# A Flamingo-style block on one core: GpSimd's weight splitting and zeroing placed among the attention's groups

## The chip, the cores and the metric

The kernel runs on one core of a Trainium2 chip. The time is the device time of one execution in microseconds; the profile's span leaves out a little at its two ends. The core has a matrix engine (TensorE, PE in the profile, with its weight loads as PEld), a vector engine (VectorE, DVE), an activation engine (ScalarE, ACT), a general engine (GpSimd, POOL) and a queue of transfers (SyncE, SP). Each engine runs its own list of instructions in order; between engines, and for results of its own that an engine reads again, semaphores keep the order.

## What is computed

Two layers, each a cross attention and a mixture of experts (MoE), over 2 x 512 tokens of width 128 and a context of 2 x 154 tokens. Each of the four sublayers is added to x with a gate:

```
x = x + tanh(g_xattn[0]) * L0_xattn(layernorm(x), ctx)    # 16 heads of 64, layer-normed q and k
x = x + tanh(g_ffn[0])   * L0_ffn(layernorm(x))           # 8 experts, top 2, capacity; silu(x @ w_gate.T) @ w_down[e].T
x = x + tanh(g_xattn[1]) * L1_xattn(ctx, ctx, layernorm(x))   # 16 heads of 8, exp features, softmax
x = x + tanh(g_ffn[1])   * L1_ffn(layernorm(x))           # 8 experts, top 1, gelu
```

## The kernel before

The order of each engine's work is written out by hand, one function an engine, and so are all waits. Tensors are cut into 8 tiles of 128 tokens (`T`; 4 a batch, `TB`) and the 32 pairs of batch and head into 8 groups of four (`GT`; 4 a batch, `NG`).

The first attention runs from about 86 us on over the groups g = 0 to 7. For each group TensorE writes five score tiles of 128x512 to PSUM (four heads, and one of the keys' tails); ScalarE turns each into an exponential twice, as f32 (L538) and as f16 (L541, semaphore `s_eh`); GpSimd subtracts the two and so makes the f16 remainder `el` (L551, `s_el`); TensorE then sums them (L428, which waits for all five remainders of its group) and multiplies both with the values (L443, L446). Beside that VectorE reduces maxima (L563), transposes them (L571), brings queries out of PSUM (L519) and normalises heads (L577 to L585). `attention_pool` calls `beside(g)` behind the five subtractions of a group. In the kernel before, `beside0` does something for g = 3 alone: it scales the output bias (L1331) and adds it to x (L1333).

When the groups are through, TensorE projects the heads of the second batch (L453), after having projected those of the first. VectorE adds the first batch's projection to x and takes its statistics (`residual(0, 0)`: L964, L971, L974), normalises the heads of the last group (L577 to L585), and makes the first batch's layer norm: `ln_variance(1, 0)` (L980), ScalarE's `inverse` (L1412, L1413), three small steps on 128x4 numbers (L953, L954, L955), four tiles of 128x128 with `tensor_scalar` (L987). Two tiny instructions for the biases of the second attention follow (L1110), and then `residual(0, 1)`, which waits for the second batch's projection (`s_wo`). TensorE, behind the projection, transposes the normalised tiles of the first batch (`ln_pe(1, 0)`, L808), makes value features (L1621) and the first half of the router's logits (L829), runs two filling matmuls (L351), transposes the second batch (`ln_pe(1, 1)`, L808) and starts the MoE's hidden layer (L1634, which waits for `s_wg` 1). ScalarE copies the transposed halves out (L816, L818), and `ln_dve` (L822) makes their remainder; `ln_dve(dve, 0)` stands on VectorE between the statistics of the second batch and its scaling. The experts' matmuls (L1676) wait for `s_wg` 2.

GpSimd, behind its last group, splits the MoE's weights: `wgf` (128x256) and `wdf` (128x2048) arrive in f32, and each gets an f16 high part of the scaled weights (L1350), is scaled by 64 in place (L1351), and gets an f16 low part (L1354, in pieces of 512); after each of the two `s_wg` goes up. The high and low parts of `wdf` lie over the queries of tiles 2 and 3 (`wds`), the first over `wgs`. Then it zeroes `kb`, the key blocks of the second attention, which lie over the keys `kT` of the first (L1358, four memsets of 128x1280 f32), zeroes `vcb` (L1360, `s_kz`), sets ones in `va1` and `vcb` (L1361, L1365) and zeroes two tables (L1367, L1368). ScalarE waits for `s_kz` before the second attention's key features. SP issues the loads of `wdf` and `wgf` at the end of the first projections (L904, L905), then the transfers of the maxima of all eight groups (L524), then waits for `s_wg` 2 and issues the loads of the second MoE's first two experts (L916, L917) into the space of `wdf`.

Of the kernel before, what the change touches and what calls it, by code (L numbers as in the profile page):

```python
# [17 lines left out]
ALU = mybir.AluOpType  # L18
ACT = mybir.ActivationFunctionType
AX = mybir.AxisListType  # L20
F32 = mybir.dt.float32
# [12 lines left out]
G = 4  # L34
NG = NH // G
GT = B * NG
# [7 lines left out]
WS = 64.0  # L44
# [12 lines left out]
def build(nc, x_d, out_d, rows_d, ident_d, tri_d, ctx_d, wq_d, wk_d, wv_d, wo_d, cols_d, fmq_d, unused_d,  # L57
          wgate_d, wdown_d, wrouter_d, fcw_d, wr_d, w1_d, b1_d, w2_d, b2_d):
    with ExitStack() as ctx:
        def sb(name, shape, dt=F32):  # L60
            return ctx.enter_context(nc.sbuf_tensor(name, shape, dt))

        def sem(name):
            return ctx.enter_context(nc.semaphore(name))
# [23 lines left out]
        def row(name):  # L88
            a, b = ROW[name]
            return rows[:, a:b]  # L90
# [20 lines left out]
        kT = sb("kT", [P, 2, B, NH, KW], F16)  # L111
# [22 lines left out]
        wgs = sb("wgs", [P, 2, F0], F16)  # L134
# [6 lines left out]
        wdf, wgf = stage[:, 0:2048], stage[:, 2048:2304]  # L141
        fmq = stage[:, 2560:3072].rearrange("p (g j r) -> p g j r", g=NG, j=G)
        fcw = stage[:, 4096:4608].rearrange("p (g n) -> p g n", g=NG)
        wds = qs_flat[:, 4096:8192].rearrange("p (v c n) -> p v c n", v=2, c=2)
# [6 lines left out]
        kb = kT[:].rearrange("p w b h k -> p (w b h k)").bitcast(F32)\  # L151
# [43 lines left out]
        dma = {n: sem("ld_" + n) for n in ("x", "rows", "ident", "tri", "ctx", "wq", "wk", "wv",  # L195
                                           "wo", "small", "wdown", "wgate", "fcw", "fmq")}
        dma_e = [sem(f"ld_expert{r}") for r in range(2)]
        s_wg = sem("ffn0_weights_split")
# [94 lines left out]
        s_qt = sem("queries_transposed")  # L293
# [3 lines left out]
        s_mx = sem("maxima")  # L297
        s_mt = sem("maxima_transposed")
        s_md = [sem(f"maxima_in_stacks{r}") for r in range(2)]
        s_s2 = sem("scores")  # L300
# [19 lines left out]
        for _n in range(NJ):  # L320
            kind, i = JOBS[_n]
# [43 lines left out]
        SL = len(SLOTS)  # L365
# [179 lines left out]
        def attention_pool(pool, beside):  # L545
            for g in range(GT):
                for n, slot in enumerate(SLOTS):
                    pool.wait_ge(s_eh, SL * g + n + 1)
                    if g >= 2:
                        pool.wait_ge(s_pv, 3 * (g - 1))  # L550
                    pool.tensor_tensor(el[:, g % 2, slot, :], e32[:, slot, :], eh[:, g % 2, slot, :],  # L551
                                       ALU.subtract).then_inc(s_el, 1)
                beside(g)
# [715 lines left out]
        def _(pool):  # L1269
# [3 lines left out]
            def cast(dst, src):  # L1273
                return pool.tensor_scalar(dst, src, 1.0, 0.0, ALU.mult, ALU.add)  # L1274
# [29 lines left out]
            for n in range(NJ + 2):  # L1304
                if 0 <= n - 1 < NJ and JOBS[n - 1][0] == "kv":
                    c = JOBS[n - 1][1]
# [4 lines left out]
                if 0 <= n - 2 < NJ and JOBS[n - 2][0] == "q":  # L1311
                    t = JOBS[n - 2][1]
                    pool.wait_ge(s_qh, t + 1)
                    for h in range(0, NH, G):
                        last = pool.tensor_tensor(qs[:, t, h:h + G, 1, 0:HD - 1], qn[:, t % 2, h:h + G, 0:HD - 1],  # L1315
                                                  qs[:, t, h:h + G, 0, 0:HD - 1], ALU.subtract)
                    last.then_inc(s_ql, 1)
                if n in KTJOB:
                    g = KTJOB.index(n)
                    pool.wait_ge(s_kf, g + 1)  # L1320
                    b, h = g // NG, G * (g % NG)
                    pool.wait_ge(s_kh, g + 1)
                    for j in range(0, G, 2):
                        last = pool.tensor_tensor(kT[:, 1, b, h + j:h + j + 2, :], kf[:, g % 2, j:j + 2, :],
                                                  kT[:, 0, b, h + j:h + j + 2, :], ALU.subtract)
                    last.then_inc(s_kl, 1)
            def beside0(g):
                if g == 3:
                    pool.wait_ge(s_tanh, 1)
                    pool.wait_ge(s_xn, T)  # L1330
                    pool.tensor_scalar(obo[:, 0, :], row("bo"), th[:, 0:1], 0.0, ALU.mult, ALU.add).then_inc(s_bo, 1)  # L1331
                    pool.wait_ge(s_bo, 1)
                    pool.tensor_tensor(x[:], x[:], obo[:, 0, :].unsqueeze(1).to_broadcast([P, T, D]),  # L1333
                                       ALU.add).then_inc(s_bo, 1)

            attention_pool(pool, beside0)
            links = [0]

            def link(ins):
                links[0] += 1  # L1340
                ins.then_inc(s_pool, 1)
                pool.wait_ge(s_pool, links[0])


            pool.wait_ge(dma["wgate"], 16)
            pool.wait_ge(dma["wdown"], 16)
            pool.wait_ge(s_qt, 2 * GT)
            wd_hi, wd_lo = (wds[:, w].rearrange("p c n -> p (c n)") for w in range(2))
            for w, hi, lo in ((wgf, wgs[:, 0, :], wgs[:, 1, :]), (wdf, wd_hi, wd_lo)):
                pool.tensor_scalar(hi, w, WS, 0.0, ALU.mult, ALU.add)  # L1350
                link(pool.tensor_scalar(w, w, WS, 0.0, ALU.mult, ALU.add))  # L1351
                step = min(w.shape[-1], 512)
                for a in range(0, w.shape[-1], step):
                    last = pool.tensor_tensor(lo[:, a:a + step], w[:, a:a + step], hi[:, a:a + step], ALU.subtract)  # L1354
                last.then_inc(s_wg, 1)
            pool.wait_ge(s_pv, 3 * GT)
            for i in range(0, GT, 2):
                last = pool.memset(kb[:, i:i + 2].rearrange("p i j k -> p (i j k)"), 0.0)  # L1358
            link(last)
            pool.memset(vcb, 0.0).then_inc(s_kz, 1)  # L1360
            pool.memset(va1[:, :, :, FD:R1], 1.0).then_inc(s_vz, 1)  # L1361
            pool.wait_ge(s_kz, 1)
# [456 lines left out]
```

## Time and profile before

| what | us |
|---|---|
| median of 3 runs | 371.25 |
| the runs | 369.6, 371.25, 373.86 |
| the profiled execution, its own time | 374.12 |
| its span | 372.3 |

The time of the profiled execution is 1.82 us more than its span and lies 2.87 us over the median. In the span TensorE is busy for 84%, VectorE for 68%, ScalarE for 49% and GpSimd for 44%. Busy shares are means over stages with different limits; the stage that the change touches lies between about 93 us and 187 us.

### The profile page before, as it was taken

The numbers are of one execution on the slowest core, as the hardware profiler recorded it, in microseconds if no ns is written. First come the engines' busy times: TensorE is split into PE (matmuls) and PEld (weight loads), VectorE is DVE, ScalarE is ACT, GpSimd is POOL, SyncE is SP. The second block draws the span as 40 slices with busy tenths as digits, with TensorE's granted clock in tenths as the row PEclk, the third lists the DMA queues.
The fourth block names the chain that finished last, engine by engine and source line by source line (L and its number), as shares of the span: only waits on it lengthen the run. The fifth ranks groups of instructions, "written<-read, shape, count | busy, mean of one in ns | idle before, by whom it ended". The sixth has DMA issues, their size and how long they took to land.

```text
span 372.3 us, 5935 instructions
## 1 busy us (share of the span) xinstructions
PE 312.2 (84%) x1987; PEld 159.5 (43%) x1987; DVE 253.3 (68%) x676; ACT 183.3 (49%) x368; POOL 163.3 (44%) x188
## 2 busy tenths in 40 slices
PE   0987997967899999999669999799999898057993
PEld 0433442434344444646544453333335264026881
DVE  5896779497477777438978997546666764405773
ACT  2353864761966666350169621245552712008991
POOL 4632754591855675569800100222233310620665
PEclk9996998755899999999998999699999996569996
DMA  7910000140000000000300000011212100154010
GB/s 235 300 47 0 0 3 0 15 169 2 1 2 2 0 3 0 2 2 3 114 0 2 1 0 3 1 57 57 62 58 70 46 0 2 71 150 107 24 34 5
DMA packets 13742, 15.35 MB, mean 41 GB/s; under 512 B 2944, under 2 KB 10123, under 8 KB 13584
## 3 DMA queue, kind: packets, MB, share of 16 engines
q1 hardware_dynamic: 12848, 13.38, 12.3%
q0 software_dynamic: 864, 1.58, 1.3%
q8 instruction: 17, 0.28, 0.3%
q14 instruction: 13, 0.11, 0.1%
HBM read 13.28 MB, written 4.01 MB: 46 GB/s over the span
## 4 chain that ended last, share of the span: by engine, by line
PE 48%; DVE 21%; issue 10%; POOL 9%; ACT 9%; DMA 2%; POOLq 0%; ACTq 0%; DVEq 0%
PE ps L635 7%; POOL el L551 6%; PE ps L1676 6%; PE ps L1556 4%; DVE e L987 2%; PE ps L622 2%; PE ps L1570 2%; PE ps L1724 2%; PE ps L1738 2%; PE ps L673 2%; PE ps L678 2%; PE ps L453 2%; PE ps L668 2%; PE ps L647 2%; PE ps L351 2%
## 5 line engine op out<-in xcount | busy, mean ns | idle before, releaser
L551 POOL TENSOR_TENSOR el<-e,eh 128x512 f16<-128x512 f32 x40 | 45.5, 1157 | 33.6 <-ACT eh L541 33.6
L764 DVE TENSOR_REDUCE qT<-ps 128x2 f32<-128x308 f32 x64 | 27.4, 470 | 21.6 <-PE ps L635 21.6
L538 ACT ACTIVATE e<-ps 128x512 f32<-128x512 f32 x40 | 24.6, 616 | 29.4 <-PE ps L401 14.9
L1379 POOL TENSOR_TENSOR big<-stage,big 128x512 f16<-128x512 f32 x16 | 18.6, 1182 | 44.1 <-ACT big L1517 44.1
L563 DVE TENSOR_REDUCE mx<-ps 128x2 f16<-128x308 f32 x64 | 27.8, 480 | 8.8 <-PE ps L382 8.3
L635 PE MATMUL ps<-kT,big 64*128 64x308 f32 x128 | 29.1, 486 | 2.3 <-DVE qT L764 2.2
L1395 POOL DMA_INDIRECT out<-work,ids_i x15 | 16.7, 1117 | 24.9 <-DVE work L1265 17.7
L1556 PE MATMUL ps<-stage,ctxT 128*128 128x512 f32 x48 | 24.9, 666 | 1.0 <-DVE work L1079 0.8
L1676 PE MATMUL ps<-big,work 128*128 128x512 f16 x96 | 22.8, 395 | 2.7 <-DVE work L1126 2.7
L541 ACT ACTIVATE eh<-ps 128x512 f16<-128x512 f32 x40 | 24.8, 620 | 0.0
L351 PE MATMUL ps<-ident 128*128 128x512 f16 x36 | 12.9, 487 | 13.7 <-issue 13.6
L1315 POOL TENSOR_TENSOR big<-work,big 128x252 f16<-128x252 f32 x32 | 20.3, 668 | 7.7 <-ACT big L1459 7.7
L396 PE MATMUL ps<-qT,kT 128*128 128x512 f16 x64 | 20.1, 404 | 4.0 <-ACT eh L541 4.0
L635 PEld LDWEIGHTS ps<-kT,big 64*128 64x128 f32 x128 | 12.9, 190 | 24.4 <-DVE qT L764 16.8
L1570 PE MATMUL ps<-ident,work 128*128 128x128 f32 x64 | 16.8, 322 | 6.3 <-POOL work L1274 5.0
L382 PE MATMUL ps<-kT,qT 128*128 128x154 f16 x128 | 17.0, 256 | 5.9 <-ACT qT L517 2.3
L1556 PE MATMUL ps<-stage,el 128*128 128x512 f32 x32 | 19.3, 733 | 0.2 <-DVE vc L1097 0.2
L1433 ACT ACTIVATE work<-ps 128x512 f32<-128x512 f32 x24 | 13.6, 592 | 10.8 <-PE ps L1556 10.8
L734 ACT ACTIVATE big<-ps,fbias,cols 128x512 f32<-128x512 f32 x8 | 6.2, 778 | 24.7 <-PE ps L622 24.7
L1538 ACT ACTIVATE stage<-ps,b1s 128x128 f32<-128x128 f32 x60 | 17.1, 367 | 1.7 <-PE ps L1724 1.6
L1570 PEld LDWEIGHTS ps<-ident,work 128*128 128x128 f32 x64 | 9.9, 155 | 18.7 <-issue 14.3
L816 ACT ACTIVATE e<-ps 128x512 f32<-128x512 f32 x6 | 3.6, 597 | 28.9 <-PE ps L808 28.9
(267 smaller groups left out, 717.9 us busy)
## 6 DMA issues: line engine op xcount, KB each, us to landing
stage<-w_in SPq DMA_DIRECT2D x16, 256.0 KB, 2.9
sorted_tokens<-unused_in SPq DMA_DIRECT2D x1, 1927.5 KB, 13.4
stage<-wdown_in SPq DMA_DIRECT2D x1, 1024.0 KB, 4.7
work<-sorted_tokens SPq DMA_DIRECT2D x3, 258.0 KB, 5.3
work<-sorted_tokens SPq DMA_DIRECT2D x3, 256.0 KB, 3.4
stage<-wk_in SPq DMA_DIRECT2D x1, 512.0 KB, 3.5
pay<-x_in SPq DMA_DIRECT2D x1, 512.0 KB, 7.9
stage<-wv_in SPq DMA_DIRECT2D x1, 512.0 KB, 8.7
```

The costliest lines, as they stand in the source:

```text
L351: pe.matmul(ps[:, bank, :], ident16[:], ident16[:].unsqueeze(1).to_broadcast([P, N // P, P]), start=True, stop=True)
L396: last = pe.matmul(ps[:, s_bank(n), :], kT[:, w, b, h, 0:KA], qT[:, g % 3, slot, :], start=(w == 0), stop=(w == 1))
L538: act.activation(e32[:, slot, :], ps[:, s_bank(i), :], ACT.Exp).then_inc(s_e, 1)
L541: act.activation(eh[:, it % 2, slot, :], ps[:, s_bank(i), :], ACT.Exp).then_inc(s_eh, 1)
L551: pool.tensor_tensor(el[:, g % 2, slot, :], e32[:, slot, :], eh[:, g % 2, slot, :], ALU.subtract).then_inc(s_el, 1)
L563: dve.tensor_reduce(mx0[:, g % 2, 2 * half:2 * half + 2, j], ps[:, half, 0:2 * M].rearrange("p (u m) -> p u m", u=2), AX.X, ALU.max).then_ ...
L635: pe.matmul(ps[:, max_bank(TB * g + t, u), 0:2 * M], qT1[lo:hi, g, t * P:t * P + P], kb[lo:hi, g, 2 * u:2 * u + 2, 0:M], start=True, stop= ...
L764: dve.tensor_reduce(mx1[:, g % 2, t, 2 * u:2 * u + 2], ps[:, max_bank(TB * g + t, u), 0:2 * M].rearrange("p (j m) -> p j m", j=2), AX.X, A ...
L1315: last = pool.tensor_tensor(qs[:, t, h:h + G, 1, 0:HD - 1], qn[:, t % 2, h:h + G, 0:HD - 1], qs[:, t, h:h + G, 0, 0:HD - 1], ALU.subtract)
L1556: pe.matmul(pair(n)[:, half, :], x, w[:, half * 512:half * 512 + 512], start=True, stop=True)\
L1570: last = pe.transpose(ps[:, 6 + j // 2, o:o + w], km[0:w, c, h0 + j].rearrange("p a d -> p (a d)"), ident[0:w, 0:w])
L1676: last = pe.matmul(ps[:, 2 * (t % 2) + u, :], hh0[:, c, a, t * P:(t + 1) * P], wds[:, w, c, u * 512:u * 512 + 512], start=(n == 0), stop=( ...
```

## The change

The splitting is cut up and put into `beside0`. Behind the subtractions of group 0 GpSimd waits for the transfer of `wgf`, scales it in place, casts it to the high part and subtracts the low part (`s_wg` 1). Behind group 1 it waits for the transfer of `wdf` and scales it in place; behind group 2 it waits until the queries of the first batch are transposed (`s_qt`, 2 * NG) and casts the high part; behind groups 4 and 5 it subtracts two pieces of 512 each for the low part (`s_wg` 2 behind the last). Behind group 6 it zeroes both halves (`w`) of the keys of batch 0, behind group 7 those of batch 1; both wait for the scores and maxima of their batch. The high part is now made from the scaled weights. `link` marks an instruction whose end GpSimd waits for: `cast` has it now too. What follows (`s_pv`, `vcb`, `va1`, the tables) stands as before. Nothing is changed on the other engines.

```diff
-            attention_pool(pool, beside0)
+                if g == 0:
+                    pool.wait_ge(dma["wgate"], 16)
+                    scaled(wgf)
+                    link(cast(wgs[:, 0, :], wgf))
+                    pool.tensor_tensor(wgs[:, 1, :], wgf, wgs[:, 0, :], ALU.subtract).then_inc(s_wg, 1)
+                if g == 1:
+                    pool.wait_ge(dma["wdown"], 16)
+                    scaled(wdf)
+                if g == 2:
+                    pool.wait_ge(s_qt, 2 * NG)
+                    link(cast(wd_hi, wdf))
+                if g in (4, 5):
+                    for a in (0, 512):
+                        a += 1024 * (g - 4)
+                        last = pool.tensor_tensor(wd_lo[:, a:a + 512], wdf[:, a:a + 512], wd_hi[:, a:a + 512], ALU.subtract)
+                    if g == 5:
+                        last.then_inc(s_wg, 1)
+                if g == 6:
+                    zeroed(0)
...
-            pool.wait_ge(dma["wgate"], 16)
-            pool.wait_ge(dma["wdown"], 16)
-            pool.wait_ge(s_qt, 2 * GT)
             wd_hi, wd_lo = (wds[:, w].rearrange("p c n -> p (c n)") for w in range(2))
-            for w, hi, lo in ((wgf, wgs[:, 0, :], wgs[:, 1, :]), (wdf, wd_hi, wd_lo)):
-                pool.tensor_scalar(hi, w, WS, 0.0, ALU.mult, ALU.add)
+
+            def scaled(w):
                 link(pool.tensor_scalar(w, w, WS, 0.0, ALU.mult, ALU.add))
-                step = min(w.shape[-1], 512)
-                for a in range(0, w.shape[-1], step):
-                    last = pool.tensor_tensor(lo[:, a:a + step], w[:, a:a + step], hi[:, a:a + step], ALU.subtract)
-                last.then_inc(s_wg, 1)
+
+            def zeroed(b):
+
+                pool.wait_ge(s_s2, SL * NG * (b + 1))
+                pool.wait_ge(s_mx, 2 * G * NG * (b + 1))
+                for w in range(2):
+                    last = pool.memset(kT[:, w, b].rearrange("p h k -> p (h k)").bitcast(F32), 0.0)
+                link(last)
+
+            attention_pool(pool, beside0)
+            zeroed(1)
+
             pool.wait_ge(s_pv, 3 * GT)
-            for i in range(0, GT, 2):
-                last = pool.memset(kb[:, i:i + 2].rearrange("p i j k -> p (i j k)"), 0.0)
-            link(last)
             pool.memset(vcb, 0.0).then_inc(s_kz, 1)
```

## Rows read from the trace of the kernel before

**Rows 1.** Chain that ended last, 86 to 200 us: start, length in us, what

```profile
173.56 0.23 DVE lnv L980
...
174.28 0.61 DVE lnv L953
...
176.04 1.09 DVE lnv L955
...
177.42 5.29 DVE e L987 x3
```

**Rows 2.** Timeline of DVE, 168 to 189 us: start, length in us, instruction, tiles, count

```profile
171.53 0.71 DVE L580 STREAM_TRANSPOSE big<-rs 128x512 f32<-128x512 f32 x1
...
182.89 0.73 DVE L964 SCALAR_TENSOR_TENSOR pay<-ps,th,pay 128x512 f32<-128x512 f32 x1
...
185.05 0.68 DVE L822 TENSOR_TENSOR el<-ps,el 128x512 f16<-128x512 f32 x1
185.66 0.16 DVE L953 TENSOR_TENSOR lnv<-lnv 128x4 f32<-128x4 f32 x1
...
186.25 1.11 DVE L987 TENSOR_SCALAR e<-pay,mv,lnv 128x128 f32<-128x128 f32 x4
...
188.90 0.69 DVE L822 TENSOR_TENSOR el<-ps,el 128x512 f16<-128x512 f32 x1 [1.54 <-ACT el L818]
```

**Rows 3.** Timeline of POOL, 167 to 185 us, the same columns

```profile
167.25 0.41 POOL L1350 TENSOR_SCALAR wgs<-stage 128x256 f16<-128x256 f32 x1
...
168.74 1.90 POOL L1350 TENSOR_SCALAR big<-stage 128x2048 f16<-128x2048 f32 x1
...
172.59 4.51 POOL L1354 TENSOR_TENSOR big<-stage,big 128x512 f16<-128x512 f32 x4
177.04 4.49 POOL L1358 MEMSET kT<- 128x1280 f32 x4
181.59 0.98 POOL L1360 MEMSET vc<- 128x1024 f32 x1
...
184.56 0.53 POOL L1368 MEMSET qT<- 128x512 f32 x1
```

**Rows 4.** Timeline of all engines, 172 to 188 us: TensorE's rows

```profile
172.22 0.38 PE L446 MATMUL ps<-el,vc 128*128 128x512 f16 x1
...
172.44 7.31 PE L453 MATMUL ps<-stage,work 128*128 128x128 f32 x64
...
186.65 1.10 PE L808 MATMUL ps<-ident,e 128*128 128x128 f32 x4 [1.04 <-DVE e L987]
```

**Rows 5.** Windows: us; busy PE, PEld, DVE, ACT, POOL; PEclk; DMA share; GB/s

```profile
180.00:183.00 3.00, 0.74 (x5) 0.51 (x6) 3.00 (x7) 0.00 (x0) 2.94 (x4) 1.00 0.48 159
...
195.00:199.00 4.00, 3.64 (x43) 1.97 (x44) 2.48 (x8) 3.88 (x7) 0.00 (x0) 0.57 0.00 0
```

**Rows 6.** Timeline, 118 to 141 us, around group 3: GpSimd's subtractions, TensorE's sums

```profile
119.56 3.39 POOL L551 TENSOR_TENSOR el<-e,eh 128x512 f16<-128x512 f32 x3 [0.74 <-ACT eh L541]
...
127.25 1.16 POOL L551 TENSOR_TENSOR el<-e,eh 128x512 f16<-128x512 f32 x1 [1.33 <-ACT eh L541]
...
129.93 0.40 PE L428 MATMUL ps<-eh,ones 128*32 128x512 f16 x4
...
130.99 4.53 POOL L551 TENSOR_TENSOR el<-e,eh 128x512 f16<-128x512 f32 x4
...
138.74 3.39 POOL L551 TENSOR_TENSOR el<-e,eh 128x512 f16<-128x512 f32 x3 [0.74 <-ACT eh L541]
```

**Rows 7.** Timeline of all engines, 147 to 160 us, and of POOL: before group 7

```profile
150.33 2.62 SPq L524 DMA_DIRECT2D qT<-mx0T  x4
...
157.56 1.03 PE L396 MATMUL ps<-qT,kT 128*128 128x512 f16 x4
...
159.36 3.39 POOL L551 TENSOR_TENSOR el<-e,eh 128x512 f16<-128x512 f32 x3 [2.85 <-ACT eh L541]
```

**Rows 8.** By tile mx0T: count, shortest/median/longest ns of VectorE's transposes

```profile
L571 DVE STREAM_TRANSPOSE mx0T<-mx x8: 311/312/313, 86.1 to 150.0; 128x128 f16<-128x128 f16 x8
```

## The prediction

> **What bounds the kernel now.** I read the page first. Busy shares say only that TensorE leads; they don't say what a change on GpSimd can bring. So I went to the chain that ended last, cut to the first attention and what follows it. In the attention it names GpSimd's subtraction (L551) often, which would speak against giving GpSimd more to do there; that is tested below. Behind the attention the chain runs on VectorE through the layer norm of the first batch, and there the lengths are odd [rows 1]: three steps on 128x4 numbers (L953 to L955) take 0.61 us and twice 1.09 us, and three of the four tiles of L987 cover 5.29 us. The same code some ten us later, for the second batch, takes 0.16 us for such a step and 1.11 us for four tiles [rows 2]. The work is the same; the company is not. The timeline of GpSimd [rows 3] shows it: from 172.59 four subtractions of 1.13 us run back to back, and the slow steps end where these end (L955 at 177.13, the last subtraction at 177.10). From 177.04 to 181.53 the four memsets of `kb` run, followed at 181.59 by that of `vcb`, and L987 comes through at 182.71. So VectorE is held by GpSimd in these steps. Not every step is: L580, a transpose from SBUF, has its 0.71 us beside a `tensor_scalar` of GpSimd [rows 2, 3], and L964, which reads PSUM, has 0.73 us beside a memset.
>
> What waits for the held steps? `residual(0, 1)` on VectorE stands behind them and starts at 182.89 [rows 2]. What it needs from TensorE, the projection of the second batch, is there at 172.44 + 7.31 = 179.75 [rows 4]. In 180 to 183 us TensorE is busy for 0.74 of 3.00 us [rows 5]: it waits for VectorE. That is the whole prize: 182.89 - 179.77 = 3.12 us (0.02 for the semaphore). Beyond it the projection sets the pace, and the change doesn't touch that.
>
> **Part one: what goes away behind the attention.** Before, GpSimd works without a break from 167.25 to 185.09 (184.56 + 0.53). The split takes 167.25 to 177.10, the `kb` memsets 4.49 us, the rest 181.59 to 185.09, or 3.50 us [rows 3]. After, at 167.28 only the two memsets of batch 1 remain in front, 2 x 1.12 = 2.25 us, until 169.6. They lie beside L964 and the first statistics, which weren't held before either. Then GpSimd waits for the last product with the values, 172.22 + 0.38 = 172.60 [rows 4], and its last 3.50 us run from 172.65 to 176.15.
>
> These meet the layer norm. Bounds from both sides: if nothing is held, L953 starts at 174.28 as before, the three steps take 0.59 us (185.66 to 186.25), the tiles 1.11, L1110 about 0.2 (182.71 to 182.89), and VectorE is ready at 176.2. If the very first step (L980, at 173.56) is held until all of GpSimd's run is over: 176.15 + 0.16 for L980 (as the free L953), 0.49 until L953 (174.28 less 173.79), 0.59, 1.11 and 0.2 make 178.7. Both lie before 179.75, by 3.5 and by 1.0 us, so in both cases the remaining contention costs nothing, and VectorE waits for the projection instead. I take something between, since this run has waits between its short memsets.
>
> Which of VectorE's steps GpSimd holds, the rows say by themselves: L953, with two inputs from SBUF, and L987, a `tensor_scalar` from SBUF to SBUF, but not L580 or L964 [rows 1, 2]. The Trainium skill ("GPSIMD Engine Reference", Key points) states the same line: GpSimd shares its SBUF interfaces with VectorE and contends with VectorE's instructions in a two-port mode and with those that have two SBUF inputs. By that rule the last 3.50 us of GpSimd's work still hold the layer norm after the change, which speaks against a full gain; this is the upper of the two bounds, and by both the sum is the same.
>
> **Part two: what is late next.** At 179.77 `residual(0, 1)` and TensorE's transposes of the first batch (L808) start together. `ln_dve(0)` (L822) is the next thing in VectorE's order. In the second half, transposes and copies need from 186.65 to 188.90, 2.25 us, until L822 starts [rows 2, 4]; now that is 179.77 + 2.25 = 182.02. The statistics path is there first: L822 came 2.16 us after L964's start before, which would be 181.93. So L822 starts at 182.02 instead of 185.05: 3.03 us earlier, 0.09 less than the prize. ScalarE's two steps for the second batch (`inverse`, 0.49 us from L980's end to L953's start) come behind its copies, from about 182.02 to 182.5; L953 of the second batch is due at 182.02 + 0.61 = 182.63. From there on everything follows L953, L987 and L808 as before, now at 186.65 - 3.03 = 183.6. Between 180.87 (179.77 + 1.10) and that lie TensorE's value features, router and filling matmuls, which I take to fit; if they don't, tenths of a us are lost. Nothing after it hangs on an absolute time: `s_wg` and `s_kz` come long before anyone asks. I carry 3.03 us to the end.
>
> **Part three: what is added in the attention.** The instructions are the same in number and size, only their order with `link` is new. Per group, from [rows 3]: behind group 0 a block of three, 167.25 to 168.74, 1.5 us; behind 1 and 2 one of 1.90 us each with about 0.1 for the wait; behind 4 and 5 two subtractions, 2 x 1.13 = 2.3 us each; behind 6 two memsets, 2.25 us. The experiment for this is already in the trace: behind group 3 the bias work sits between 128.41 (127.25 + 1.16) and 130.99, 2.58 us, more than any of the new ones [rows 6]. Group 3 began at 119.56 and group 5 begins at 138.74, 19.18 us or twice 9.59 later, as every pair of groups in the middle of the attention: the subtractions behind the bias work ran as a block of four and the fifth was on time. Its five remainders were done at 128.41, TensorE's sums came at 129.93, so 1.5 us of room are left at the end, 1.33 us idle stand before the fifth, and the insertion could be 2.58 + 1.33 + 1.52 = 5.4 us before TensorE waited. The six new ones are hidden at price 0. If the cover were gone, their 12 us would go straight onto the path. Behind group 6 GpSimd is idle for 2.85 us before 159.36 [rows 7], and 2.25 us fit in whole.
>
> Queues: SP waits for `s_wg` 2, but only behind all transfers of maxima. Their last issue ends at 150.33 + 2.62 = 152.95; `s_wg` 2 now comes at 128.41 + 2 x 9.59 + 2.3 = 149.9. So the first experts' four loads are issued at 153 instead of 177, behind group 7's maxima in the same queue. These have until 157.56 [rows 7]. The loads no longer lie beside the layer norm; I cost both at 0.
>
> Does VectorE suffer in the attention? Its transposes of maxima (L571), the only SBUF reader near the insertions, take 311 to 313 ns in all eight groups, the one beside the bias work too [rows 8]. Price 0.
>
> **Sum.** 374.12 - 3.03 = 371.1 us against the profiled execution's own time (span 372.3 to 369.3). That execution is 2.87 us over the median, so for the median: 371.25 - 3.03 = 368.2 us, 0.8%.
>
> **Rivals.**
> One, contention stays in part: GpSimd's last run or its hold on VectorE reaches past 177.15, and each us beyond costs one. With 1.5 us lost, 369.7 us. Against it stands the room of 1.0 us in the worst count. 0.10.
> Two, the clock: TensorE's granted clock is 0.57 in 195 to 199 us, mostly 1.2 GHz, behind an idle stretch, and 1.00 before [rows 5]. With the gap at 180 to 183 filled, it may fall later or not there. The 3.64 busy us would take 3.64 x 0.57 = 2.07, so 1.57 more gained: 366.6 us. Against it: the idle stretch just before 195 stays. 0.13.
> Three, slower: the inserted `tensor_scalar` and memset hold VectorE's SBUF steps within a group (L571, on which the maxima's transfers hang), and score tiles come late. Held for 1.9 us in four groups it costs 7.6 us, net 4.6: 375.8 us. It decides from 3.0 us on. For it speaks only that the trace has no memset beside L571; against it L580. 0.06.
> Four, the early loads delay group 7's maxima by more than the 4.6 us between 152.95 and 157.56, less the time that they take to land: at 2 us too late, 370.2 us. 0.05.
>
> **How the numbers follow.** The forecast has 0.62, with 367.0 to 369.4 for itself; the rivals 0.34; 0.04 stays for what I don't see. The runs before spread from 369.6 to 373.86, so a median of a few carries about 1.5 us of its own. The range 365.8 to 370.8 takes in rivals one, two and four. A change of under 1% can hardly be told from none here. Faster by over 1% means under 367.5: a quarter of the forecast's share by spread, most of rival two, 0.29. Slower by over 1% 0.07, the rest 0.64.
>
> **What would show it.** In the profile after: subtractions of L551 still every 9.59 us; L987 of the first batch done before 179.8 and at no more than about 3.5 us for four; TensorE's L808 directly behind L453, without the gap; L964 waiting for L453. I am wrong if the groups' pace grows, if L987 is still on the chain, or if the 3 us come back behind L1634.

## The result, and the profile after

| | us |
|---|---|
| before, median of 20 runs | 373.46 |
| after, median of 20 runs | 370.02 |
| ratio, 95% interval | 0.9929 [0.9905, 0.9954] |
| profiled execution, span before / after | 372.3 / 367.5 |

The change makes the kernel faster by 0.7%, with an interval of 0.5 to 1.0%. Of 373.46 us that is 2.65 us (1.7 to 3.5). The ratio is taken over the fast runs of both kernels; the two medians as they stand lie 3.44 us apart, inside the same interval. Single executions of one kernel spread over some 5 to 7 us, and the long ones mostly show the lower granted clock of TensorE (373.52 us at 0.897, 368.54 at 0.914), so the spans of two profiles say little by themselves. The two shown here differ by 4.8 us, and it is best to cut this sum by places both have. TensorE's second projection (L453, 64 of them) starts at 172.44 before and at 171.19 after: 1.25 us come from ahead of the place. They aren't a gain of the change: GpSimd's first subtraction of group 0, which stands ahead of the first insertion, is already 1.42 us earlier (93.79 and 92.37). From there to the transposes of the second batch (L808, the four of 1.10 us) it is 14.21 us before and 11.12 after: 3.09 us. From these to the end it is 185.65 and 185.19: 0.46 us. So in these two profiles the change itself gives 3.1 us, in one place.

Timeline of the kernel after, all engines, 164 to 200 us, of which the rows of GpSimd, VectorE and TensorE that answer to [rows 2, 3, 4] (start, length in us, instruction, count):

```profile
165.97 2.27 POOL L1372 MEMSET kT<- 128x1280 f32 x2
...
171.19 7.31 PE L453 MATMUL ps<-stage,work 128*128 128x128 f32 x64
171.47 0.95 POOL L1379 MEMSET vc<- 128x1024 f32 x1 [3.24 <-PE ps L446]
172.22 0.23 DVE L980 TENSOR_SCALAR lnv<-mv 128x4 f32<-128x4 f32 x1
...
172.96 0.16 DVE L953 TENSOR_TENSOR lnv<-lnv 128x4 f32<-128x4 f32 x1 [0.51 <-ACT lnv L1432]
...
173.15 0.16 DVE L954 SCALAR_TENSOR_TENSOR lnv<-lnv 128x4 f32<-128x4 f32 x1
173.35 0.16 DVE L955 SCALAR_TENSOR_TENSOR lnv<-lnv 128x4 f32<-128x4 f32 x1
173.55 1.48 DVE L987 TENSOR_SCALAR e<-pay,mv,lnv 128x128 f32<-128x128 f32 x4
...
174.34 0.60 POOL L1387 MEMSET qT<- 128x512 f32 x1
...
178.33 0.60 PE L808 MATMUL ps<-ident,e 128*128 128x128 f32 x4
178.53 0.75 DVE L964 SCALAR_TENSOR_TENSOR pay<-ps,th,pay 128x512 f32<-128x512 f32 x1 [3.50 <-PE ps L453]
...
180.72 0.68 DVE L822 TENSOR_TENSOR el<-ps,el 128x512 f16<-128x512 f32 x1
...
182.31 1.10 PE L808 MATMUL ps<-ident,e 128*128 128x128 f32 x4 [1.04 <-DVE e L987]
```

For comparison, the four tiles in the kernel before (VectorE, 157 to 205 us):

```profile
177.16 5.55 DVE L987 TENSOR_SCALAR e<-pay,mv,lnv 128x128 f32<-128x128 f32 x4
```

The reader is to see three things. The small steps take 0.16 us, and the four tiles 1.48 us instead of 5.55. VectorE then has nothing to do for 3.50 us, and what it waits for is L453: the wait has changed sides. And L808 stands behind the projection without the gap of before.

The attention in between, GpSimd's timeline of the kernel after, 90 to 240 us, with the insertions (as [rows 6]):

```profile
113.93 1.16 POOL L551 TENSOR_TENSOR el<-e,eh 128x512 f16<-128x512 f32 x1 [0.60 <-ACT eh L541]
...
117.53 1.90 POOL L1274 TENSOR_SCALAR big<-stage 128x2048 f16<-128x2048 f32 x1
119.52 3.39 POOL L551 TENSOR_TENSOR el<-e,eh 128x512 f16<-128x512 f32 x3
123.52 1.16 POOL L551 TENSOR_TENSOR el<-e,eh 128x512 f16<-128x512 f32 x1 [0.61 <-ACT eh L541]
...
158.16 3.39 POOL L551 TENSOR_TENSOR el<-e,eh 128x512 f16<-128x512 f32 x3 [0.70 <-POOL kT L1372]
```

The fourth subtraction of a group, which waits for ScalarE and so shows the true pace, comes at 113.93 and 123.52, 9.59 us apart as before; of the 1.82 us of idle time that stood in front of it 0.6 are left. The insertions are paid out of idle time.

### The profile page after: what moved, and what is told of

Read it like the earlier page. It is cut to its first block, busy times and chain, and to the rows that moved or that the text cites. A ratio compares the mean times of both kernels' runs of the same rounds, so it can differ in the third digit from the quotient of the medians.

```text
span 367.5 us, 5937 instructions
## 1 busy us (share of the span) xinstructions
PE 308.2 (84%) x1987; PEld 157.5 (43%) x1987; DVE 245.6 (67%) x676; ACT 183.2 (50%) x368; POOL 163.2 (44%) x188
## 4 chain that ended last, share of the span: by engine, by line
PE 43%; DVE 8%; POOL 6%; issue 6%; ACT 4%; DMA 1%; POOLq 0%; ACTq 0%; DVEq 0%
PE ps L635 7%; PE ps L1695 6%; POOL el L551 4%; PE ps L453 4%; PE ps L622 2%; PE ps L1757 2%; PE ps L1743 2%; PE ps L673 2%; PE ps L678 2%; PE ps L647 2%; PE ps L668 2%; PE ps L351 2%; PE ps L656 2%; PE ps L446 1%; PE ps L443 1%
## 5 line engine op out<-in xcount | busy, mean ns | idle before, releaser
L538 ACT ACTIVATE e<-ps 128x512 f32<-128x512 f32 x40 | 24.6, 616 | 29.8 <-PE ps L401 14.9
L351 PE MATMUL ps<-ident 128*128 128x512 f16 x36 | 11.8, 449 | 13.7 <-issue 13.5
L1589 PE MATMUL ps<-ident,work 128*128 128x128 f32 x64 | 15.9, 308 | 6.1 <-POOL work L1274 5.0
L1390 POOL TENSOR_TENSOR pay<-pay,work 128x128 f32<-128x128 f32 x7 | 3.1, 437 | 37.1 <-DVE work L1167 37.1
```

Of the source, the lines that this page charges most:

```text
L351: pe.matmul(ps[:, bank, :], ident16[:], ident16[:].unsqueeze(1).to_broadcast([P, N // P, P]), start=True, stop=True)
L538: act.activation(e32[:, slot, :], ps[:, s_bank(i), :], ACT.Exp).then_inc(s_e, 1)
L1589: last = pe.transpose(ps[:, 6 + j // 2, o:o + w], km[0:w, c, h0 + j].rearrange("p a d -> p (a d)"), ident[0:w, 0:w])
```

## The experiments

One yardstick serves in all: from the start of the 64 L453 to the start of the L964 behind them. It is 182.89 - 172.44 = 10.45 us before, and 178.53 - 171.19 = 7.34 us after, which is the projection's own length; it can't be less. It needs no comparison of whole times, but it says nothing of what comes behind L964. Six of the runs are one execution each, which is enough for the yardstick and not for a whole time.

**The two halves alone.** First the zeroing of the key blocks is moved and the split stays at the end (shortened, and set against the kernel after):

```diff
-                if g == 0: ... scaled(wgf), cast, subtract      (and g == 1, 2, 4, 5)
                 if g == 6:
                     zeroed(0)
             attention_pool(pool, beside0)
             zeroed(1)
+            (the split as in the kernel before)
             pool.wait_ge(s_pv, 3 * GT)
```

> Only the zeroing of the key blocks is moved; the whole split of the weights stays behind the attention. Yardstick in the profile: from the start of TensorE's second projection (L453, 64 of them) to the start of VectorE's second residual step (L964). It was 10.45 us before and is 7.34 after the change, where the projection ends. Contention theory: GpSimd's subtractions now lie at about 174.9 to 179.4 beside L954 to L987, and its last memsets behind them, so the yardstick is about 9 us and about half of the 3 us is gained. Rival (the experts' loads, which GpSimd's semaphore releases, disturb the layer norm): the loads come at about 179, so nothing or nearly all is gained, and L953 to L955 take 0.16 us each. Group pace 9.59 us as ever.

Timeline, 162 to 192 us:

```profile
168.91 7.31 PE L453 MATMUL ps<-stage,work 128*128 128x128 f32 x64
169.39 1.91 POOL L1365 TENSOR_SCALAR stage<-stage 128x2048 f32<-128x2048 f32 x1
169.94 1.38 DVE L980 TENSOR_SCALAR lnv<-mv 128x4 f32<-128x4 f32 x1
171.38 4.51 POOL L1368 TENSOR_TENSOR big<-stage,big 128x512 f16<-128x512 f32 x4
171.83 0.73 DVE L953 TENSOR_TENSOR lnv<-lnv 128x4 f32<-128x4 f32 x1 [0.51 <-ACT lnv L1424]
...
174.83 3.07 DVE L987 TENSOR_SCALAR e<-pay,mv,lnv 128x128 f32<-128x128 f32 x4
...
178.08 0.74 DVE L964 SCALAR_TENSOR_TENSOR pay<-ps,th,pay 128x512 f32<-128x512 f32 x1
```

Yardstick 9.17 us, as expected; 1.3 of the 3.1 us. The steps wait for the ends of GpSimd's instructions: L980 ends with the `tensor_scalar` of GpSimd (169.39 + 1.91). The whole time came out at 0.9899 [0.9862, 0.9937] of before, more than the 1.3 us of the yardstick explain. I have no cause for that rest beyond the clock, which in the profile of this run falls less in the second attention (0.93 granted in 225 to 250 us against 0.86 in the kernel before and after). In that profile this is worth 1.47 us: from the experts' first matmul to the L964 of the fourth layer norm it is 280.90 - 190.56 = 90.34 us here, 282.84 - 191.03 = 91.81 in the kernel after, and 90.36 and 90.37 in the profiles of the runs with wq earlier and of the last kernel below, which are granted 0.93 there too. Whether this is the kernel or luck stays open.

Then the split is moved and the four memsets stay (set against the kernel after):

```diff
-                if g == 6:
-                    zeroed(0)
             attention_pool(pool, beside0)
-            zeroed(1)
             pool.wait_ge(s_pv, 3 * GT)
+            for i in range(0, GT, 2):
+                last = pool.memset(kb[:, i:i + 2].rearrange("p i j k -> p (i j k)"), 0.0)
+            link(last)
```

> Only the split of the weights is moved; the four memsets of the key blocks stay behind the attention and wait for its last product, as before. Contention theory: GpSimd's memsets run 172.65 to 177.15 and its rest to 180.65 (on the clock of the kernel before), which holds L980 until about 177.1 and the tiles of L987 until about 180.7; yardstick about 8.4 us, 2 us of the 3 gained. Rival (loads): the loads are gone from the layer norm, so the yardstick is 7.34 as after the whole change. Rival (the subtractions alone did the harm): 7.34 too. Both rivals fall if L987 still stretches over more than 3 us.

Timeline, 162 to 192 us:

```profile
171.12 7.31 PE L453 MATMUL ps<-stage,work 128*128 128x128 f32 x64
171.35 4.50 POOL L1376 MEMSET kT<- 128x1280 f32 x4 [5.39 <-PE ps L446]
172.16 1.48 DVE L980 TENSOR_SCALAR lnv<-mv 128x4 f32<-128x4 f32 x1
174.15 0.16 DVE L953 TENSOR_TENSOR lnv<-lnv 128x4 f32<-128x4 f32 x1 [0.51 <-ACT lnv L1431]
...
174.75 2.29 DVE L987 TENSOR_SCALAR e<-pay,mv,lnv 128x128 f32<-128x128 f32 x4
...
178.47 0.75 DVE L964 SCALAR_TENSOR_TENSOR pay<-ps,th,pay 128x512 f32<-128x512 f32 x1 [1.18 <-PE ps L453]
```

Yardstick 7.35 us, not 8.4: this half alone gives all (whole time 0.9942 [0.9903, 0.9982]). My expectation was too high for two reasons that the rows show. The memsets didn't hold L980 to the end of their row: it came through at 173.64, about where the second of four ended (the row runs from 171.35 to 175.85). And beside memsets L953 to L955 take 0.16 us each (they run at 174.15 to 174.72), while L980 was held for 1.48 us. These memsets don't hold the steps with two inputs, as the subtractions do.

**Is it the loads?** In the kernel before, the loads of the first two experts (1 MB) begin at 177.13, inside the layer norm; after the change they are gone from there. Both kernels were changed in this alone:

```diff
             sp.wait_ge(s_wg, 2)
+            sp.wait_ge(s_x0, 1)             (kernel before: loads later)
+            sp.wait_ge(s_pv, 3 * GT)        (kernel after: loads into the layer norm)
```

> The kernel before, with the loads of the first two experts of the second MoE issued some 20 us later, behind both layer norms. Contention theory: nothing changes, the yardstick stays at 10.45 us, L953 to L955 at about 0.6, 1.1 and 1.1 us and the four tiles of L987 at about 5.5 us. Rival (loads): the yardstick falls towards 7.34 us.

> The changed kernel, with the loads of the first two experts held back until the last product of the first attention, so that 1 MB lands beside the layer norm, as before the change. Contention theory: the yardstick stays at 7.34 us, L987 at about 1.5 us for four tiles. Rival (loads): the yardstick goes back towards 10.45 us.

Yardsticks 179.44 - 169.01 = 10.43 us and 176.41 - 169.06 = 7.35 us; the four tiles take 5.55 and 1.48 us as in their parents. The loads do nothing to the layer norm, in either direction.

**Which instruction holds which step.** Four subtractions of the split's form go where the run with the split alone moved had four memsets, 4.5 us both:

```diff
             pool.wait_ge(s_pv, 3 * GT)
+            for n in range(4):
+                last = pool.tensor_tensor(el[:, 1, n, :], e32[:, G, :], eh[:, 1, n, :], ALU.subtract)
+            link(last)
             pool.memset(vcb, 0.0).then_inc(s_kz, 1)
```

> The changed kernel with four subtractions of 128x512 (f16 out of f32 and f16, values that nobody reads) between GpSimd's wait for the last product and the zeroing of vcb: 4.5 us in the place where the run with the split alone moved had its four memsets. That run had L953 to L955 at 0.16 us each and a yardstick of 7.35 us. If only instructions of GpSimd that read two inputs hold VectorE's steps with two SBUF inputs, L953 to L955 take 0.7, 1.1 and 1.1 us here, while L980 (one input) is held less than the 1.48 us beside the memsets; the yardstick is 7.4 to 8 us, as the last tile comes at about the end of the projection. Rival (any instruction of GpSimd holds any such step): the memsets would have held L953 too, which they didn't; here then nothing new is to be seen.

Timeline, 166 to 186 us:

```profile
169.47 4.51 POOL L1380 TENSOR_TENSOR el<-e,eh 128x512 f16<-128x512 f32 x4 [3.27 <-PE ps L446]
170.19 0.46 DVE L980 TENSOR_SCALAR lnv<-mv 128x4 f32<-128x4 f32 x1
171.16 0.60 DVE L953 TENSOR_TENSOR lnv<-lnv 128x4 f32<-128x4 f32 x1 [0.51 <-ACT lnv L1435]
171.79 1.08 DVE L954 SCALAR_TENSOR_TENSOR lnv<-lnv 128x4 f32<-128x4 f32 x1
172.91 1.08 DVE L955 SCALAR_TENSOR_TENSOR lnv<-lnv 128x4 f32<-128x4 f32 x1
```

As expected: same place, same length, and now the two-input steps are held for 0.60, 1.08 and 1.08 us, each until a subtraction ends. The yardstick is 7.35 us: 2.3 us of holding in these three steps, and still hidden by the projection.

**Why the four tiles took 5.5 us.** By its trace the kernel before lost most of its 3.1 us in L987 beside the four memsets. By tile its four L987 take 0.86 us at least and 4.45 at most: the first two wait through the whole run of memsets. The row of L987 by itself, 176 to 183 us:

```profile
L987 DVE TENSOR_SCALAR e<-pay,mv,lnv x4: 864/2650/4449, 177.2 to 181.8; 128x128 f32<-128x128 f32 x4
```

(Count, then shortest, median and longest in ns.) This run keeps the kernel before as it is and only puts GpSimd's wait for its own end behind each memset:

```diff
             for i in range(0, GT, 2):
-                last = pool.memset(kb[:, i:i + 2].rearrange("p i j k -> p (i j k)"), 0.0)
-            link(last)
+                link(pool.memset(kb[:, i:i + 2].rearrange("p i j k -> p (i j k)"), 0.0))
```

> The kernel before, with a wait for its own end behind each of the four memsets of the key blocks. If a run of queued memsets keeps VectorE out as a whole, and a gap lets one step in, each tile of L987 comes at one boundary: 178.2, 179.4, 180.5 and 181.6 on the clock of the kernel before, L964 at about 182, and the yardstick falls from 10.45 to about 9.5 us. Rival (queuing has nothing to do with it): 10.45 us and the first two tiles again take over 4 us.

Timeline, 166 to 186 us:

```profile
169.03 7.31 PE L453 MATMUL ps<-stage,work 128*128 128x128 f32 x64
...
173.63 4.89 POOL L1358 MEMSET kT<- 128x1280 f32 x4
...
173.75 2.44 DVE L987 TENSOR_SCALAR e<-pay,mv,lnv 128x128 f32<-128x128 f32 x4
176.11 0.33 DVE L1110 SCALAR_TENSOR_TENSOR fbias<-cols 128x1 f32<-128x1 f32 x2
...
176.38 0.75 DVE L964 SCALAR_TENSOR_TENSOR pay<-ps,th,pay 128x512 f32<-128x512 f32 x1
...
181.24 2.77 PE L1633 MATMUL ps<-el,wgs 128*128 128x512 f16 x6
```

Yardstick 7.35 us: three waits more, 0.4 us more for GpSimd, and the whole gain of the yardstick is there, better than the 9.5 that I expected, since two tiles come through at a gap. So GpSimd may work beside the layer norm: it is enough that its four memsets don't stand in line without a wait between them.

Two limits belong to this. The rest of the holding isn't gone but hidden, and only just: L964 starts here right behind L1110, where in the kernel after VectorE waits 3.50 us for the projection. And a row of four memsets costs nothing by itself: in the run with the split alone moved it stands beside the layer norm too, without waits, and the yardstick is 7.35 us. The 3.1 us were lost because the subtractions held the small steps first and the queued memsets then held the tiles. Taking the memsets away is not enough where that moves the subtractions: with the zeroing alone moved these begin 2.47 us behind the start of L453 instead of 0.15, and one tile takes 2.49 us, to the end of two memsets (`vcb`, `va1`) that stand in line behind them.

**What a low clock takes back.** The last row above is one that the yardstick doesn't see. These six matmuls of the MoE's hidden layer (L1634 in the kernel before) take 1.46 us in the kernel after:

```profile
183.24 1.46 PE L1653 MATMUL ps<-el,wgs 128*128 128x512 f16 x6
```

In the run with the memsets apart they take 2.77 us, at a granted clock of 0.50 in 181.3 to 184 us (the lower level, 1.2 GHz). From the start of L453 to the experts' first matmul it is 22.92 us in the profile before and 19.84 in that after, but 21.18 here: 1.3 of the 3.1 us are given back. Of the eleven profiles with a yardstick of about 7.35 us, four lie at 19.84 or 19.85 and seven at 21.08 to 21.33, with and without the change; of the three with a longer yardstick none has this low stretch. No run shows what decides it.

**How much GpSimd can take in the attention.** In the kernel after, the cast is repeated behind group 4, two and five times more:

```diff
+                if g == 4:
+                    for _ in range(2):          (5 in the other run)
+                        link(cast(wd_hi, wdf))
                 if g in (4, 5):
```

> The changed kernel with the cast of the high part repeated twice more behind group 4, so that GpSimd's insertion there is 2.3 + 2 x 2.0 = 6.3 us instead of 2.3. The prediction's room of 5.4 us, read from the group beside the bias work, says: TensorE's sums of group 5 come about 0.9 us late, the distance from group 3's first subtraction to group 7's grows by about 0.9 us and every other group keeps 9.59 us. Rival (GpSimd is what paces the attention, as the chain of waits names it): the whole 4.0 us is added. Rival (VectorE is held by the casts): L571 and the other steps of VectorE are longer than 0.31 us there.

> As the run with two more casts, with five more: the insertion is 2.3 + 5 x 2.0 = 12.3 us. With a room of 5.4 us TensorE comes 6.9 us late and stays so; beyond the room each us costs one. Rival (the room is larger, since PE and ScalarE can run ahead): markedly under 6 us. Rival (GpSimd paces): 10 us.

The measure here is the stretch from the last subtraction of group 3 to that of group 7. It is 166.12 - 127.25 = 38.87 us before, 164.87 - 126.00 = 38.87 after, and 38.87 in the run with the zeroing alone. GpSimd's timeline of the run with two more casts, 90 to 182 us:

```profile
127.19 1.15 POOL L551 TENSOR_TENSOR el<-e,eh 128x512 f16<-128x512 f32 x1 [1.33 <-ACT eh L541]
...
137.90 3.88 POOL L1274 TENSOR_SCALAR big<-stage 128x2048 f16<-128x2048 f32 x2
141.86 2.28 POOL L1352 TENSOR_TENSOR big<-stage,big 128x512 f16<-128x512 f32 x2
144.10 5.60 POOL L551 TENSOR_TENSOR el<-e,eh 128x512 f16<-128x512 f32 x5
...
166.77 1.16 POOL L551 TENSOR_TENSOR el<-e,eh 128x512 f16<-128x512 f32 x1 [0.66 <-ACT eh L541]
```

The stretch is 39.58 us, 0.71 more, for an insertion of 144.10 - 137.90 = 6.20 us: a room of 5.5 us, where the prediction read 5.4 from the group beside the bias work. With five more casts the insertion is 12.12 us and the stretch 46.89, 8.02 more, where the room says 6.7. The windows of this run show where the rest can come from:

```profile
145.00:150.00 5.00, 0.32 (x5) 0.95 0.00 0
150.00:155.00 5.00, 3.28 (x16) 0.50 0.02 4
```

(PE busy, granted clock, DMA share, GB/s.) TensorE stood idle for some 4.7 us and then ran at 0.50, 1.2 GHz, for the next five. L571 stays at 0.31 us in both runs. One execution of each took 373.06 and 377.95 us.

**The same effect elsewhere.** The profile after has two more places where GpSimd holds a layer norm's small steps: L953 for 1.72 us at 18.47, beside L1302, and L953 and L954 for 1.07 and 1.09 us at 289.15, beside the low part of expert 6. Three kernels take these up, one by one and together, and a fourth puts both edits and the waits between the memsets into the kernel before:

```diff
             for e in range(E1):                       (expert 6 later)
+                if e == GT - 2:
+                    pool.wait_ge(s_xn, 3 * T + TB)
                 weights_lo(e)
...
+            pool.wait_ge(s_wc, 2)                     (wq earlier: moved up ahead of the small casts)
+            pool.tensor_tensor(heads(wq), heads(wq), ..., ALU.add).then_inc(s_wc, 1)
             pool.wait_ge(dma["small"], 5 * 16)
```

> The changed kernel, where GpSimd starts the low part of the second MoE's expert 6 only when VectorE has scaled the first batch of the fourth layer norm. There GpSimd's subtraction holds L953 and L954 for 1.07 and 1.09 us instead of 0.16 us, and TensorE waits 1.56 us for VectorE (L775) before L668. Contention theory: both steps take 0.16 us, L775 starts about 1.8 us earlier, and TensorE's wait of 1.56 us goes; 1.5 us of the whole, ratio to the kernel before about 0.989 against 0.993 for the change. Rival (TensorE or ScalarE are the bound there anyway, or GpSimd's later subtractions hold the next steps): nothing.

> The changed kernel, where GpSimd adds the means to wq (L1302, 1.90 us) before its small casts and memsets, so at about 16.8 us instead of 18.3 us. There it holds L953 of the very first layer norm for 1.72 us instead of 0.17 us. Contention theory: the hold ends at about 18.7 instead of 20.2 us, or falls on L980 instead; L987 starts about 0.8 to 1.5 us earlier and TensorE's first transposes with it. Rival (something else paces the projections): L987 comes earlier, but the attention does not begin earlier.

> The changed kernel with both of these edits. Contention theory: about 2.5 us less than the changed kernel, ratio to the kernel before about 0.986. Rival: as the changed kernel, 0.993.

> The kernel before with its split and zeroing left behind the attention, a wait behind each of the four memsets, and the two edits at the other layer norms. If the four waits give all that moving the work gave (yardstick 7.35 us in the run with them alone), this is as fast as the changed kernel with both edits, ratio about 0.986. Rival (moving the work gave something that the waits do not): slower than that one by up to 3 us.

| kernel | ratio to before | interval |
|---|---|---|
| after, expert 6 later | 0.9913 | 0.9877 to 0.9948 |
| after, wq earlier | 0.9937 | 0.9905 to 0.9968 |
| after, both | 0.9885 | 0.9842 to 0.9928 |
| before, memsets apart, both | 0.9894 | 0.9848 to 0.9939 |

Timeline of the kernel with expert 6 later, 279 to 303 us:

```profile
282.20 0.75 DVE L964 SCALAR_TENSOR_TENSOR pay<-ps,th,pay 128x512 f32<-128x512 f32 x1 [0.48 <-PE ps L678]
...
288.51 0.12 DVE L953 TENSOR_TENSOR lnv<-lnv 128x4 f32<-128x4 f32 x1
288.66 0.16 DVE L954 SCALAR_TENSOR_TENSOR lnv<-lnv 128x4 f32<-128x4 f32 x1
...
291.21 0.72 DVE L775 STREAM_TRANSPOSE qT<-ps 128x512 f32<-128x512 f32 x1 [1.04 <-PE ps L673]
...
297.71 0.75 DVE L964 SCALAR_TENSOR_TENSOR pay<-ps,th,pay 128x512 f32<-128x512 f32 x1 [1.36 <-PE ps L678]
```

The hold is gone, 1.9 us of it, but from L964 to L964 it is 15.51 us against 299.11 - 282.84 = 16.27: 0.76 us, half of the expected. L775 now waits 1.04 us for TensorE. With wq earlier the hold falls on L980 (0.97 us), L987 starts 6.18 us after the square sums (L1043) instead of 6.69, and the 64 L453 start at 169.03 us, as in six runs without this edit (168.91 to 169.18): the gain of 0.5 us is lost among the clock's. The kernels with both have the lowest medians of all run here (367.84 and 367.94 us), and the one that leaves the split and the zeroing where they were and has only waits between the memsets is as fast as the one with the change; but their intervals overlap with that of the change alone, so I don't call them faster than it.

## Why the prediction was right, and where it was not

The place and the size in the profile were right, and so was the mechanism as far as VectorE was held and TensorE waited for it. The prize was put at 3.12 us, and the yardstick gives 10.45 - 7.34 = 3.11. L822 was to come 3.03 us earlier; counted from L453 it comes 3.08 earlier (12.61 and 9.53 us), and L808 of the second batch 3.09. The first batch's transposes took 0.60 us and not 1.10, so it was the statistics path that set L822, not ScalarE's copies. GpSimd's last run was to end 3.7 us behind L453's start (176.15 less 172.44); it ended at 174.94, 3.75 behind 171.19. The groups kept their 9.59 us, and the room of 5.4 us was measured as 5.5. The experts' early loads cost nothing, and the filling of the gap at 180 us did not save the low clock further on: it is granted 0.54 in 191 to 194.5 us after the change too. Where the rival on the clock has it fall later or not at all, it went the other way in seven of the eleven profiles with the gap filled: the clock was low earlier there, which cost 1.2 to 1.5 us. It may be part of the difference between 3.03 and the measured 2.65 us; no run separates this from the spread.

**The step that failed is the base.** "So for the median: 371.25 - 3.03 = 368.2 us" took the median of three runs as the kernel's time. Over 20 runs that is 373.46, 2.2 us higher; the measured 370.02 lies only 1.23 us under 371.25, where 3.03 was forecast, while by the ratio to runs beside it it is 2.65 us, within 0.4 of the forecast. With 373.46 as the base the same sum gives 370.4; two later series of the kernel before had medians of 372.99 (19 runs) and 372.18 (23), so the base itself is known to about 1 us. 370.02 lies outside the forecast's own 367.0 to 369.4; that it still lies in the stated range of 365.8 to 370.8 is owed to the range's width. The text had the means to see it: the profiled execution itself took 374.12 and was set aside as 2.87 us too long, and the three runs lay 4.3 us apart.

**A bound was right for a reason that was half wrong.** The held case reckoned L980 held until all of GpSimd's work is over. No run showed such a hold: in the kernel after L980 took 0.23 us, though the memsets of `vcb` and `va1` stand in line there without a wait, and a row of queued memsets (1.48 us) or a long instruction (1.38 us) kept it longer, never to the end of all. And "which of VectorE's steps GpSimd holds" was read too simply: L953 is held by GpSimd's subtractions (0.60 us in the run with them put back) and not by its memsets (0.16 us). The Trainium skill ("GPSIMD Engine Reference", Key points) names two-port instructions and those with two SBUF inputs, and in that section doesn't tell GpSimd's instructions apart; the rows here do, and they decide.

**What the text missed** is that the main loss, 5.55 us for four tiles, hung on the queueing of four memsets behind the subtractions. It took them as part of "GpSimd works beside it", so moving seemed necessary; three waits bring the yardstick to the same 7.35 us.

## What to carry to other kernels

When small steps of VectorE take a microsecond, set their ends beside the ends of GpSimd's instructions: where these agree, the steps are held. Before moving GpSimd's work, look whether a wait between its queued instructions lets VectorE in, and whether VectorE is still what the next engine waits for; the gain ends there. For the room that an idle engine leaves in a loop, find a turn that already carries something more, and read how late its last result is; and take the time to which a gain of under 1% is added from many runs, since three can be 2 us off.

## What the runs showed of the hardware that I had not expected

- Four memsets of GpSimd in line (4.49 us, no wait between) kept VectorE's `tensor_scalar` of 128x128 out for up to 4.45 us; with a wait behind each, none took more than 1.26 us and four took 2.44. It isn't a rule that such a row holds to its end: in the run with the split alone moved L980 came through it after 1.48 us, and no run shows why there and not here.
- Four queued subtractions of GpSimd (4.51 us) let one step with two inputs in at each end: 0.60, 1.08, 1.08 us. Memsets in the same place held `tensor_scalar` on 128x4 numbers for 1.48 us and steps with two inputs from SBUF not at all (0.16 us).
- The hold goes by the kind of instruction, not by its size: a step on 128x4 numbers (L954, 1.08 us) waited as long as GpSimd's subtraction of 128x512 took.
